# The wait for finished stores moves from TensorE to GpSimd, and TensorE's and ScalarE's attention loops are written out

## The chip, the core and the metric

The kernel runs on one NeuronCore of one Trainium2 chip, as one program. The metric is the device time of one execution, in microseconds; the time of a kernel is the median of its runs. Five engines run a program of their own each: TensorE (PE, with its weight loads PEld), VectorE (DVE), ScalarE (ACT), GpSimd (POOL) and SyncE (SP, which here only issues transfers). They wait for each other by semaphores.

## The reference

A graph network of four layers on 3125 nodes of 256 features and 100,000 edges, sorted by destination:

```
h = relu(layernorm(x));  x = x + segment_sum(edge_weight[:, None] * h[dst], src)                # L0
h = relu(layernorm(x));  x = x + GATv2 -> batch norm -> PReLU -> GATv2 -> batch norm, residual  # L1
h = relu(layernorm(x));  x = x + sigmoid(GAT with 4 heads (h))                                  # L2
h = relu(layernorm(x));  x = x + relu(GCN(h) @ W.T + b)                                         # L3
```

Each attention layer takes a softmax over the edges of each destination: logits of an edge come from its two ends (GATv2: `leaky_relu(xl[src] + xr[dst] + eattr @ We) @ att`), then `out[dst] += alpha * h[src]`.

## The kernel before, in words

The program is a row of stages with a barrier of all engines between them: constants, a list of steps, **the building stage** (`build_matrices`, L575), the dense sum of L0 and of the GCN's counts (`spmm_dense`, L764), then for each of the two GATv2 layers node products, **an attention loop** (`gatv2_loop`, L932) and a batch norm, then the GAT's node products and **its attention loop** (`gat_loop`, L1149), and two stages of the GCN.

**The building stage** turns the sorted edge list into a matrix in memory. It makes 1440 steps. Each takes up to 128 edges that belong to one group of five destination nodes and adds, for them, 125 rows (five destinations by 25 blocks of nodes) of 264 columns: weights, counts and edge attributes. A turn is 32 steps, and GpSimd, ScalarE and TensorE work on four steps at a time (`t4`).

- ScalarE (L637) makes one-hot rows in two activations: `distance` (L638, line L641 runs once a step) and `place` (L644, L648, once in four steps), into a ring `rhs` of four buffers, and every eighth row choice (L653, L659).
- GpSimd (L623, `weigh` L627) waits for ScalarE's `placed`, copies the attributes (L630) and multiplies by the weights (L631).
- TensorE (L664, `multiply` L676) waits for both, and for VectorE's `keyed` and `done`, and multiplies (L689) into one of four PSUM banks.
- VectorE (L695) makes the other row choices (`pick_rows`, L700) and `add` (L705) adds the product to the kept rows: place `u` of a ring `kept` of 32 places gets the place before it, times `same` (zero where a new group begins), plus the product. It raises `done`.
- SyncE (L593) makes the 640 stores, one for each group of destinations. `store` (L606) waits until the store four before it has landed (`stored[q]`), then until VectorE's `done` has reached the step that finished this group (L610, a number loaded into a register), then issues two transfers (L612) from the place of the ring (another register). `stores_of` (L597) loads 16 steps and 16 places for 16 stores (L600). SyncE's and VectorE's programs are written out, with `straight`.
- The ring of 32 places can be written again only where its stores have landed. TensorE waits for that: `room_of` (L665, L668) loads, once a turn of 32 steps, two times four counts (the landed stores that steps 0 and 16 of the turn need, computed in an earlier stage), and `multiply` waits at these two points for all four `stored`. So a product that would be added to a taken place isn't made.

**The attention loops** take the edges in 220 groups of 512, ten groups a turn. SyncE loads the lists, GpSimd gathers the source rows with four indirect transfers a group into a ring of ten buffers (L982, L1206): the gathers of group t wait until group t - 10 has been summed (`group_sum`). TensorE, ScalarE and VectorE work on each group in stages, each so many groups behind the first (`mix` 1 behind, `sum_group` 4 behind in GATv2 and 8 behind in GAT). TensorE needs the block of nodes of each group as a register, for the address of an operand (`blocks_on`, L132, load in L135).

Two helpers order the stages of an engine. `pipelined` (L93) writes the first turn out, makes a loop in the program for the other 21 turns, whose waits count with the loop's register, and writes the rest out; at the start of a turn it loads the block numbers of ten groups and of the groups still on their way (14 in GATv2, 18 in GAT). `straight` (L119) writes all groups out, with constants in all waits, and loads ten block numbers for ten groups. In the attention loops SyncE, GpSimd and VectorE use `straight`, ScalarE (L1100, L1381) and TensorE (L1145, L1448) use `pipelined`. In the building stage GpSimd (L634), ScalarE (L661) and TensorE (L692) use `pipelined`.

A load of registers can add a check at run time that each value lies within its stated bounds. Every load of the kernel before names a reason to leave it out (`skip_runtime_bounds_check_because`).

Of the kernel before, what the change touches and what calls it, by code (L numbers as in the profile page):

```python
# [68 lines left out]
def flat(ap):  # L69
    return ap.rearrange("p a c -> p (a c)")  # L70
# [504 lines left out]
def build_matrices(nc, m, a, name):  # L575

    with stage_of(nc, name) as (st, block):
# [14 lines left out]
        @block.sync  # L592
        def _(sp):  # L593
            for q in range(4):
                sp.sem_inc(stored[q], 32)

            def stores_of(first, n, turn):  # L597
                got = []
                for r, (least, most) in enumerate(((1, STEPS), (0, HELD - 1))):
                    _, values = nc.values_load_multi_w_load_instructions(  # L600
                        t["stores"][r][:, bass.ds(first, n)], engines=[mybir.EngineType.SP], min_val=least, max_val=most,
                        skip_runtime_bounds_check_because="a step is at most the last one, a place of the ring below its length")
                    got.append(values)
                return list(zip(*got))

            def store(k, u, turn, of):  # L606
                steps, place = of
                q = u % 4
                sp.wait_ge(stored[q], 32 * nth(u, turn, 4, KU))
                sp.wait_ge(done, steps)  # L610
                for lo, hi in ((0, SPLIT), (SPLIT, SROWS)):
                    sp.dma_start(t["pairs"][k * SROWS + lo:k * SROWS + hi, :], kept[lo:hi, bass.ds(place, 1), :].rearrange(  # L612
                        "p s c -> p (s c)")).then_inc(stored[q], 16)
                if k % 8 == 7 and k // 8 < len(rows):
                    sp.dma_start(*rows[k // 8]).then_inc(rows_read, 16)

            straight([(0, store)], stores_of, NSUB, KU)
            for q in range(4):
                sp.wait_ge(stored[q], 32 * (NSUB // 4 + 1))
            sp.wait_ge(rows_read, 16 * len(rows))  # L620

        @block.gpsimd
        def _(pool):  # L623
            nc.gpsimd.memset(kept[:, :, EXTRA + 3:AW], 0.0).then_inc(cleared, 1)
            nc.gpsimd.memset(kept[:, HELD - 1, 0:EXTRA + 3], 0.0).then_inc(cleared, 1)  # L625

            def weigh(t4, u, turn, of):  # L627
                q = u % 4
                pool.wait_ge(placed, t4 + 1)
                nc.gpsimd.tensor_copy(rhs[q][:, :, EXTRA:EXTRA + 3], t["attr"][:, bass.ds(t4 * 4, 4), :]).then_inc(carried, 1)  # L630
                nc.gpsimd.tensor_tensor(rhs[q][:, :, P:2 * P], rhs[q][:, :, 0:P], last(t["weight"][:, bass.ds(t4 * 4, 4)], P),  # L631
                                        ALU.mult).then_inc(weighed, 1)

            pipelined(pool, [(0, weigh)], None, STEPS // 4, SU // 4)  # L634

        @block.scalar
        def _(act):  # L637
# [24 lines left out]

        @block.tensor
        def _(pe):  # L664
            def room_of(first, n, turn):  # L665
                got = [None] * n
                if not isinstance(turn, int):
                    _, values = nc.values_load_multi_w_load_instructions(  # L668
                        flat(t["room_needed"][:, bass.ds(turn * (SU // PAUSE), SU // PAUSE), :]),
                        engines=[mybir.EngineType.PE], min_val=32, max_val=32 * (NSUB // 4 + 1),  # L670
                        skip_runtime_bounds_check_because="32 for each store and 32 more, so it is positive")
                    for k in range(SU // PAUSE):
                        got[k * PAUSE // 4] = values[4 * k:4 * k + 4]
                return got

            def multiply(t4, u, turn, of):  # L676
                if of is not None:
                    for q in range(4):
                        pe.wait_ge(stored[q], of[q])
                pe.wait_ge(carried, t4 + 1)  # L680
                pe.wait_ge(weighed, t4 + 1)
                for j in range(4):
# [6 lines left out]
                    nc.tensor.matmul(m.ps[j][:, 0:EXTRA + 3], pick[(u * 4 + j) % 8], rhs[u % 4][:, j, :],  # L689
                                     start=True, stop=True).then_inc(product, 1)  # L690

            pipelined(pe, [(0, multiply)], room_of, STEPS // 4, SU // 4)  # L692

        @block.vector
        def _(dve):  # L695
# [236 lines left out]
def gatv2_loop(nc, m, name, table, c):  # L932
# [7 lines left out]
    with stage_of(nc, name) as (st, block):  # L940
# [126 lines left out]
        def _(act):  # L1067
# [29 lines left out]
                act.wait_ge(dropped, t + 1)  # L1097
                nc.scalar.activation(m.less[r][:, 0:1], m.drop[:, 0:1], ACT.Exp).then_inc(shrink, 1)

            pipelined(act, [(3, copy_turned), (4, copy_weights), (0, place), (1, mask), (3, exponentials)])  # L1100

        @block.tensor
        def _(pe):
# [32 lines left out]
            def sum_group(t, u, turn, b):  # L1136
# [3 lines left out]
                for j in range(T):  # L1140
# [1 line left out]
                                          start=(j == 0), stop=(j == T - 1))  # L1142
                mm.then_inc(group_sum, 1)

            pipelined(pe, [(3, turn_parts), (4, flip), (3, show_logits), (1, mix), (4, sum_group)],  # L1145
                      blocks_on(nc, m, mybir.EngineType.PE))


def gat_loop(nc, m, name, table):  # L1149
# [8 lines left out]
    with stage_of(nc, name) as (st, block):  # L1158
# [184 lines left out]
        def _(act):  # L1343
# [34 lines left out]
                act.wait_ge(dropped, t + 1)  # L1378
                nc.scalar.activation(m.less[r][:, 0:H], m.drop[:, 0:H], ACT.Exp).then_inc(shrink, 1)

            pipelined(act, [(4, copy_turned), (7, choose), (8, weigh), (6, shrinkage), (1, mask), (7, exponentials)])  # L1381

        @block.tensor
        def _(pe):
# [24 lines left out]
            def show_first(t, u, turn, b):  # L1409
                pe.wait_ge(masked, t + 1)  # L1410
                pe.wait_ge(copied, t + 1)
                if not isinstance(t, int) or t >= 1:
                    pe.wait_ge(seen, 2 * t - 1)
                show_heads(u, (0, 1))

# [22 lines left out]
            def mix(t, u, turn, b):  # L1438
# [4 lines left out]
                for j in range(T):  # L1443
# [1 line left out]
                                          blk(m.adst3, b, 0, 3 * H), start=True, stop=True)  # L1445
                mm.then_inc(mixed, 1)

            pipelined(pe, [(1, mix), (6, bring_top), (6, flip), (4, show_first), (4, show_last), (3, turn_parts),  # L1448
                           (8, sum_group)],
                      blocks_on(nc, m, mybir.EngineType.PE))  # L1450

# [563 lines left out]
```

## Time and profile before

| | before |
|---|---|
| median of 3 runs | 6481.76 us (6479.65 to 6489.50) |
| span of the profiled execution | 6476.5 us |
| building stage | 92 to 1031 us |
| first GATv2 loop | 1406 to 2885 us |
| second GATv2 loop | 3020 to 4508 us |
| GAT loop | 4629 to 6155 us |

The profiled execution is one run of the program; its span, from the first to the last instruction, is what all rows of the trace are counted in, and it is 5.3 us shorter than the median of the runs. In the rows, times are us from the span's start unless marked ns, L12 is line 12 of the kernel, and a "q" behind an engine's name is its instruction queue, where register, wait and transfer-issuing instructions stand. Names of tiles are those of the memory, which stages share: `xr` is the ring of kept rows in the building stage, `zs`, `ohT` and `off` are its four `rhs` buffers, `gath` and `prob` also hold its tables. "[3.16 <-remote]" says how long the engine was idle before, and what ended that.

### The profile page before, as it was taken

What the parts mean: (1) busy time and instruction counts of PE and PEld (TensorE: products, weight loads), DVE (VectorE), ACT (ScalarE), POOL (GpSimd) and SP (SyncE); (2) the same over time, 40 slices, a digit from 0 to 9 for tenths busy, and PEclk for the clock granted to TensorE, in tenths of its full rate; (3) what the DMA queues carried; (4) which work ended last, traced back from release to release, by engine and by line L of the source; (5) the groups of instructions that cost most, each with busy time, mean ns of one, the idle gap of its engine ahead of it and who ended that gap; (6) DMA issues with size and microseconds to landing.
All of it is one profiled execution on the core that took longest, in us unless ns stands there. A gap on an engine that the chain in (4) does not pass through costs nothing. (4 is left out here: it accounts for less than half of the span.)

```text
span 6476.5 us, 112764 instructions
## 1 busy us (share of the span) xinstructions
PE 4962.1 (77%) x28202; PEld 3616.4 (56%) x28559; DVE 4612.1 (71%) x17132; ACT 3308.1 (51%) x8567; POOL 3157.0 (49%) x3441
## 2 busy tenths in 40 slices
PE   4999999957777877784777777778377666667799
PEld 2444446835555655562656555556255555555588
DVE  8999993446777777775777677777477777777721
ACT  5888882025555555542555555555255555555520
POOL 2444446625555555532555555563255555555400
PEclk9999999979999999997999999999699999999999
DMA  2233347834444444422444444442233333333264
GB/s 57 62 90 103 114 119 262 308 96 99 105 103 106 105 106 106 107 64 64 104 102 105 104 102 105 105 107 66 65 98 100 101 101 102 101 100 101 74 161 115
DMA packets 606518, 695.46 MB, mean 107 GB/s; under 512 B 243043, under 2 KB 512656, under 8 KB 599802
## 3 DMA queue, kind: packets, MB, share of 16 engines
q0 software_dynamic: 128832, 362.75, 22.4%
q1 hardware_dynamic: 477370, 329.75, 18.5%
q14 instruction: 270, 2.21, 0.1%
q8 instruction: 46, 0.75, 0.0%
HBM read 589.91 MB, written 102.19 MB: 107 GB/s over the span
## 5 line engine op out<-in xcount | busy, mean ns | idle before, releaser
L982 POOL DMA_INDIRECT gath<-table,src_col x880 | 845.4, 961 | 892.0 <-issue 623.6
L982 POOL DMA_INDIRECT h<-table,src_col x880 | 840.7, 955 | 584.4 <-issue 584.4
L1121 PE MATMUL psum<-xr 128*128 x3520 | 1040.5, 398 | 36.1 <-ACT xr L1083 18.8
L1070 ACT CAST rows<-psum 128x128 bf16<-128x128 f32 x440 | 116.7, 265 | 1200.9 <-remote 762.6
L705 DVE SCALAR_TENSOR_TENSOR xr<-xr,gath,psum 128x259 f32<-128x259 f32 x1440 | 685.8, 476 | 27.1 <-PE psum L689 5.7
L1206 POOL DMA_INDIRECT gath<-table,src_col x440 | 423.3, 962 | 498.6 <-issue 335.1
L1121 PEld LDWEIGHTS psum<-xr 128*128 128x128 f32 x3520 | 550.5, 197 | 203.0 <-issue 54.3
L1007 DVE TENSOR_REDUCE seen<-psum 128x1 f32<-128x512 f32 x440 | 303.6, 690 | 496.2 <-PE psum L1132 357.4
L1001 DVE SCALAR_TENSOR_TENSOR zs<-zs,mean 128x256 f32<-128x256 f32 x1760 | 649.6, 423 | 0.0
L1206 POOL DMA_INDIRECT h<-table,src_col x440 | 421.9, 959 | 298.8 <-issue 298.8
L1122 PE MATMUL psum<-We,eaT 128*128 128x256 bf16 x1760 | 489.4, 278 | 0.0
L1141 PE MATMUL psum<-gath,prob 128*128 128x257 f32 x1760 | 432.9, 390 | 61.1 <-DVE acc L1053 52.5
L641 ACT ACTIVATE xr<-irow,gath 128x128 f32<-128x128 f32 x1440 | 457.3, 388 | 32.3 <-ACT zs L648 6.9
L1141 PE MATMUL psum<-h,prob 128*128 128x257 f32 x1760 | 430.0, 388 | 56.7 <-DVE acc L1053 37.0
L689 PE MATMUL psum<-zs,locrow 128*128 128x259 f32 x1440 | 414.4, 415 | 67.0 <-POOL zs L631 22.1
L1132 PE MATMUL psum<-rows,tilesel 128*128 128x128 bf16 x1760 | 175.0, 223 | 352.0 <-ACT rows L1070 298.1
L737 PE MATMUL psum<-h,xr 128*128 128x256 f32 x1900 | 420.1, 381 | 22.9 <-ACT h L281 13.1
L700 DVE TENSOR_SCALAR locrow<-psum,acc 128x128 f32<-128x128 f32 x1260 | 434.0, 345 | 0.3 <-POOL xr L625 0.3
L994 DVE TENSOR_TENSOR zs<-psum,gath 128x1024 f32<-128x1024 f32 x220 | 269.4, 1224 | 231.3 <-remote 156.2
L1141 PEld LDWEIGHTS psum<-gath,prob 128*128 128x128 f32 x1760 | 324.2, 194 | 141.9 <-issue 87.1
L1141 PEld LDWEIGHTS psum<-h,prob 128*128 128x128 f32 x1760 | 322.0, 193 | 133.2 <-issue 74.6
L737 PEld LDWEIGHTS psum<-h,xr 128*128 128x128 f32 x1900 | 363.7, 191 | 52.8 <-issue 1.1
(330 smaller groups left out, 11867.1 us busy)
## 6 DMA issues: line engine op xcount, KB each, us to landing
locrow<-g_locb SPq DMA_DIRECT2D x660, 128.0 KB
pairs<-xr SPq DMA_DIRECT2D x640, 115.5 KB
xr<-pairs SPq DMA_DIRECT2D x13, 1716.0 KB
gath<-table,src_col POOLq DMA_INDIRECT x1320
h<-table,src_col POOLq DMA_INDIRECT x1320
xr<-pairs SPq DMA_DIRECT2D x25, 832.0 KB
acc<-pairs SPq DMA_DIRECT2D x12, 1716.0 KB
xr<-pairs SPq DMA_DIRECT2D x13, 1584.0 KB
```

The source lines that it names most:

```text
L641: ins = nc.scalar.activation(gap[u % 2][:, j, :], m.irow[:, :], ACT.Abs, bias=col(t["low"], t4 * 4 + j))
L689: nc.tensor.matmul(m.ps[j][:, 0:EXTRA + 3], pick[(u * 4 + j) % 8], rhs[u % 4][:, j, :], start=True, stop=True).then_inc(product, 1)
L700: nc.vector.tensor_scalar(pick[u % 8], numbers, t["key"][:, g:g + 1], None, ALU.is_equal).then_inc(keyed, 1)
L705: nc.vector.scalar_tensor_tensor(kept[:, u, 0:EXTRA + 3], kept[:, (u - 1) % HELD, 0:EXTRA + 3], t["same"][:, g:g + 1], m.ps[u % 4][:, 0:EX ...
L737: mm = nc.tensor.matmul(sums_of(m, half, hb), lhs(i, hb), m.h[:, db, :], start=False, stop=(db == NB - 1 and (hb % 2 == 1 or hb == n - 1)))
L982: pool.indirect_dma_start(m.gath[r][:, j, :], None, table, bass.IndirectOffsetOnAxis(m.src_col[r][:, j:j + 1], 0)).then_inc(gathered[r], 16)
L1001: ins = nc.vector.scalar_tensor_tensor(m.zs[q][:, j, :], m.zs[q][:, j, :], 0.0, m.att_relu[:, :], ALU.max, ALU.mult, accum_out=m.dots[:, j ...
L1007: nc.vector.tensor_reduce(m.seen[:, 0:1], shown_ps[:, :], AX.X, ALU.max).then_inc(seen, 1)
L1121: nc.tensor.matmul(zb[q][:, j, :], m.hot[r][:, j, :], blk(m.xr, b, 0, D), start=True, stop=False)
L1122: mm = nc.tensor.matmul(zb[q][:, j, :], m.eaT[r][:, e], m.We12[c][:, :], start=False, stop=True)
L1141: mm = nc.tensor.matmul(sum_ps[:, 0:WA], m.prob[:, 0, j * P:(j + 1) * P], m.gath[u % RG][:, j, 0:WA], start=(j == 0), stop=(j == T - 1))
L1206: pool.indirect_dma_start(m.gath[r][:, j, :], None, table, bass.IndirectOffsetOnAxis(m.src_col[r][:, j:j + 1], 0)).then_inc(gathered[r], 16)
```

## The change

In the building stage the wait for room moves, with its load of counts, from TensorE's `multiply` to GpSimd's `weigh`, in front of the wait for `placed`. On GpSimd the load doesn't leave out the bounds check. SyncE's load of steps doesn't leave it out any more either; that of the places still does. In the three attention loops TensorE's and ScalarE's programs are ordered by `straight`. The last edit makes a test simpler that `straight` doesn't need. All of the diff:

```
@@ -595,13 +595,12 @@
                 sp.sem_inc(stored[q], 32)
 
             def stores_of(first, n, turn):
-                got = []
-                for r, (least, most) in enumerate(((1, STEPS), (0, HELD - 1))):
-                    _, values = nc.values_load_multi_w_load_instructions(
-                        t["stores"][r][:, bass.ds(first, n)], engines=[mybir.EngineType.SP], min_val=least, max_val=most,
-                        skip_runtime_bounds_check_because="a step is at most the last one, a place of the ring below its length")
-                    got.append(values)
-                return list(zip(*got))
+                _, steps = nc.values_load_multi_w_load_instructions(
+                    t["stores"][0][:, bass.ds(first, n)], engines=[mybir.EngineType.SP], min_val=1, max_val=STEPS)
+                _, places = nc.values_load_multi_w_load_instructions(
+                    t["stores"][1][:, bass.ds(first, n)], engines=[mybir.EngineType.SP], min_val=0, max_val=HELD - 1,
+                    skip_runtime_bounds_check_because="a place of the ring is below its length")
+                return list(zip(steps, places))
 
             def store(k, u, turn, of):
                 steps, place = of
@@ -624,14 +623,27 @@
             nc.gpsimd.memset(kept[:, :, EXTRA + 3:AW], 0.0).then_inc(cleared, 1)
             nc.gpsimd.memset(kept[:, HELD - 1, 0:EXTRA + 3], 0.0).then_inc(cleared, 1)
 
+            def room_of(first, n, turn):
+                got = [None] * n
+                if not isinstance(turn, int):
+                    _, values = nc.values_load_multi_w_load_instructions(
+                        flat(t["room_needed"][:, bass.ds(turn * (SU // PAUSE), SU // PAUSE), :]),
+                        engines=[mybir.EngineType.Pool], min_val=32, max_val=32 * (NSUB // 4 + 1))
+                    for k in range(SU // PAUSE):
+                        got[k * PAUSE // 4] = values[4 * k:4 * k + 4]
+                return got
+
             def weigh(t4, u, turn, of):
                 q = u % 4
+                if of is not None:
+                    for k in range(4):
+                        pool.wait_ge(stored[k], of[k])
                 pool.wait_ge(placed, t4 + 1)
                 nc.gpsimd.tensor_copy(rhs[q][:, :, EXTRA:EXTRA + 3], t["attr"][:, bass.ds(t4 * 4, 4), :]).then_inc(carried, 1)
                 nc.gpsimd.tensor_tensor(rhs[q][:, :, P:2 * P], rhs[q][:, :, 0:P], last(t["weight"][:, bass.ds(t4 * 4, 4)], P),
                                         ALU.mult).then_inc(weighed, 1)
 
-            pipelined(pool, [(0, weigh)], None, STEPS // 4, SU // 4)
+            pipelined(pool, [(0, weigh)], room_of, STEPS // 4, SU // 4)
 
         @block.scalar
         def _(act):
@@ -662,21 +674,7 @@
 
         @block.tensor
         def _(pe):
-            def room_of(first, n, turn):
-                got = [None] * n
-                if not isinstance(turn, int):
-                    _, values = nc.values_load_multi_w_load_instructions(
-                        flat(t["room_needed"][:, bass.ds(turn * (SU // PAUSE), SU // PAUSE), :]),
-                        engines=[mybir.EngineType.PE], min_val=32, max_val=32 * (NSUB // 4 + 1),
-                        skip_runtime_bounds_check_because="32 for each store and 32 more, so it is positive")
-                    for k in range(SU // PAUSE):
-                        got[k * PAUSE // 4] = values[4 * k:4 * k + 4]
-                return got
-
             def multiply(t4, u, turn, of):
-                if of is not None:
-                    for q in range(4):
-                        pe.wait_ge(stored[q], of[q])
                 pe.wait_ge(carried, t4 + 1)
                 pe.wait_ge(weighed, t4 + 1)
                 for j in range(4):
@@ -689,7 +687,7 @@
                     nc.tensor.matmul(m.ps[j][:, 0:EXTRA + 3], pick[(u * 4 + j) % 8], rhs[u % 4][:, j, :],
                                      start=True, stop=True).then_inc(product, 1)
 
-            pipelined(pe, [(0, multiply)], room_of, STEPS // 4, SU // 4)
+            pipelined(pe, [(0, multiply)], None, STEPS // 4, SU // 4)
 
         @block.vector
         def _(dve):
@@ -1097,7 +1095,7 @@
                 act.wait_ge(dropped, t + 1)
                 nc.scalar.activation(m.less[r][:, 0:1], m.drop[:, 0:1], ACT.Exp).then_inc(shrink, 1)
 
-            pipelined(act, [(3, copy_turned), (4, copy_weights), (0, place), (1, mask), (3, exponentials)])
+            straight([(3, copy_turned), (4, copy_weights), (0, place), (1, mask), (3, exponentials)])
 
         @block.tensor
         def _(pe):
@@ -1142,7 +1140,7 @@
                                           start=(j == 0), stop=(j == T - 1))
                 mm.then_inc(group_sum, 1)
 
-            pipelined(pe, [(3, turn_parts), (4, flip), (3, show_logits), (1, mix), (4, sum_group)],
+            straight([(3, turn_parts), (4, flip), (3, show_logits), (1, mix), (4, sum_group)],
                       blocks_on(nc, m, mybir.EngineType.PE))
 
 
@@ -1378,7 +1376,7 @@
                 act.wait_ge(dropped, t + 1)
                 nc.scalar.activation(m.less[r][:, 0:H], m.drop[:, 0:H], ACT.Exp).then_inc(shrink, 1)
 
-            pipelined(act, [(4, copy_turned), (7, choose), (8, weigh), (6, shrinkage), (1, mask), (7, exponentials)])
+            straight([(4, copy_turned), (7, choose), (8, weigh), (6, shrinkage), (1, mask), (7, exponentials)])
 
         @block.tensor
         def _(pe):
@@ -1409,7 +1407,7 @@
             def show_first(t, u, turn, b):
                 pe.wait_ge(masked, t + 1)
                 pe.wait_ge(copied, t + 1)
-                if not isinstance(t, int) or t >= 1:
+                if t >= 1:
                     pe.wait_ge(seen, 2 * t - 1)
                 show_heads(u, (0, 1))
 
@@ -1445,7 +1443,7 @@
                                           blk(m.adst3, b, 0, 3 * H), start=True, stop=True)
                 mm.then_inc(mixed, 1)
 
-            pipelined(pe, [(1, mix), (6, bring_top), (6, flip), (4, show_first), (4, show_last), (3, turn_parts),
+            straight([(1, mix), (6, bring_top), (6, flip), (4, show_first), (4, show_last), (3, turn_parts),
                            (8, sum_group)],
                       blocks_on(nc, m, mybir.EngineType.PE))
```

## Rows read from the trace of the kernel before

**Rows 1.** The page: span, then each engine: busy us, share, instructions

```profile
span 6476.5 us, 112764 instructions
...
PE 4962.1 (77%) x28202; PEld 3616.4 (56%) x28559; DVE 4612.1 (71%) x17132; ACT 3308.1 (51%) x8567; POOL 3157.0 (49%) x3441
```

**Rows 2.** Stretches: length, busy us (count) of PE PEld DVE ACT POOL, clock, DMA

```profile
92.00:1031.00 939.00, 873.41 (x2880) 450.69 (x2880) 911.39 (x2695) 784.71 (x2153) 426.72 (x720) 1.00 0.32 93
...
1406.00:2885.00 1479.00, 1136.23 (x6468) 860.99 (x6579) 1033.19 (x4393) 759.27 (x1538) 844.59 (x880) 0.96 0.44 103
...
4629.00:6155.00 1526.00, 1029.85 (x8888) 794.47 (x9020) 1145.29 (x4403) 793.78 (x2862) 845.20 (x880) 0.91 0.38 98
```

**Rows 3.** Groups by line, VectorE, building stage: busy us, mean ns, idle before

```profile
L705 DVE SCALAR_TENSOR_TENSOR xr<-xr,gath,psum 128x259 f32<-128x259 f32 x1440 | 685.8, 476 | 27.1 <-PE psum L689 5.7 <-issue 2.2
```

**Rows 4.** Waits of GpSimd, building stage: us in total, times, longest

```profile
POOL zs L630 <- ACT zs L648: 256.2, 180, 2.6
POOL ohT L630 <- ACT ohT L648: 173.4, 90, 2.2
POOL off L630 <- ACT off L648: 75.6, 89, 0.9
```

**Rows 5.** Timeline of SyncE's queue: start us, length us, line, operation, count

```profile
996.06 15.00 SPq L612 DMA_DIRECT2D pairs<-xr  x32
...
1013.51 15.41 SPq L612 DMA_DIRECT2D pairs<-xr  x32
...
1031.16 0.85 SPq L800 DMA_DIRECT2D xr<-pairs  x2
```

**Rows 6.** SyncE's store by source: count, ns min/median/max, first and last start

```profile
L610 SPq EVENT_SEMAPHORE  x640: 17/17/17, 116.8 to 1028.0; - x160
...
L612 SPq FUSED_REGOPS  x1280: 46/46/55, 116.9 to 1028.5; - x183
L612 SPq DMA_DIRECT2D pairs<-xr x1280: 304/311/1124, 117.0 to 1028.6; - x183
```

**Rows 7.** Transfers issued in 92:515 and in 92:643

```profile
pairs<-xr SPq DMA_DIRECT2D x200, 115.5 KB
...
pairs<-xr SPq DMA_DIRECT2D x300, 115.5 KB
```

**Rows 8.** Timeline of GpSimd, first loop, 2055:2073 [idle before, releaser]

```profile
2058.27 0.94 POOL L982 DMA_INDIRECT h<-table,src_col  x1 [1.87 <-issue]
...
2064.78 0.94 POOL L982 DMA_INDIRECT gath<-table,src_col  x1 [1.83 <-issue]
```

**Rows 9.** Timeline of ScalarE where the first loop ends, 2862:2878

```profile
2865.05 0.27 ACT L1070 CAST rows<-psum 128x128 bf16<-128x128 f32 x1 [1.31 <-PE psum L1106]
...
2870.04 0.27 ACT L1070 CAST rows<-psum 128x128 bf16<-128x128 f32 x1 [1.31 <-PE psum L1106]
```

**Rows 10.** The room's register load on TensorE by source, columns of rows 6

```profile
L668 PEldq TENSOR_LOAD <-gath x44: 587/644/839, 114.6 to 1006.4; - x44
```

**Rows 11.** Waits of TensorE, first loop, 1560:2880, columns of rows 4

```profile
PE psum L1106 <- issue: 17.4, 10, 2.1
PE psum L1130 <- issue: 6.4, 10, 1.4
```

**Rows 12.** Timeline of ScalarE, first loop, 2005:2058

```profile
2024.87 0.27 ACT L1070 CAST rows<-psum 128x128 bf16<-128x128 f32 x1 [3.14 <-remote]
...
2031.44 0.27 ACT L1070 CAST rows<-psum 128x128 bf16<-128x128 f32 x1 [3.16 <-PE psum L1106]
...
2037.96 0.27 ACT L1070 CAST rows<-psum 128x128 bf16<-128x128 f32 x1 [2.75 <-remote]
```

**Rows 13.** Queues: TensorE's instructions on the page, then in 1038:1310 (packets, MB, share)

```profile
q8 instruction: 46, 0.75, 0.0%
...
q8 instruction: 10, 0.16, 0.2%
```

**Rows 14.** Queues in 1560:2880: the only instruction queue there

```profile
q14 instruction: 56, 0.46, 0.1%
```

## The prediction, made before the changed kernel was built

> **What bounds the kernel now.** I read the page first: no engine is busy for more than 77% of the span [rows 1], so shares decide nothing here and each stage has a limit of its own. The times of all engines by stage come next [rows 2]. The change touches four stages: the building stage, 92 to 1031 us, and the three attention loops, at about 1406, 3020 and 4629.
>
> In the **building stage** VectorE works 911.4 of 939.0 us, and its adds wait for TensorE only 5.7 us in all [rows 2, 3]. It sets the pace of one step in 0.652 us (939 by 1440). GpSimd, at work for 427 us of it [rows 2], waits 256 + 173 + 76 = 505 us for ScalarE [rows 4]. SyncE stores finished destination rows, two transfers for each of 640 stores. The end of the stage is not VectorE's: the stores are issued up to 1013.51 + 15.41 = 1028.92 us, and the next stage's first load follows at 1031.16 [rows 5]. That queue is full by then. Two runs of 16 stores begin at 996.06 and 1013.51, so 16 stores cost 17.45 us, 1.091 each: 15.00 us of issuing, and 2.45 in which the two register loads of 16 values stand [rows 5]. Over the later part the kernel asks for hardly less: 300 stores are issued by 643 us and the 340 others after it, 1028.9 - 643 = 386 us, 1.135 each [rows 7]. SyncE has about 4% to spare there, and at the very end none.
>
> In the **loops** GpSimd's gathers set the pace. The first of a group's four gathers starts after a pause of 1.8 to 1.9 us; two such begin at 2058.27 and 2064.78, 6.51 apart [rows 8], and ScalarE's casts, one a group, come as far apart [rows 12]. Where no gathers are left, the same work of TensorE, ScalarE and VectorE takes 2870.04 - 2865.05 = 4.99 us a group [rows 9]. So these three have 1.5 us of slack in each group that the gathers hold.
>
> **The change part by part.**
>
> *Range check on SyncE's steps.* Of 640 stores each now has its step checked. No check is in the trace, so it is bounded by SyncE's other small instructions. A store issues two register operations of 46 ns, two transfers of 311 and two waits of 17 [rows 6], 748 ns together; 15.00 us by 16 is 938 ns, so the six cost 32 ns each beside their own duration. A register operation then costs 78 ns and a wait-like instruction 49. I take one register operation that forms the condition, and one checking instruction halfway between the two, 64 ns: 0.142 us for each value. The low end is one instruction of 49 ns; the high end is three register operations, 0.234. A gain is excluded: they are added to a queue that has no room at its end. All 16 come in front of the next 16 stores, so a store costs 1.091 + 0.142 = 1.233 us. From store 300 on that is 643 + 340 x 1.233 = 1062 us, against 1028.9 now: **+33 us**. (From store 200, issued by 515: 515 + 440 x 1.233 = 1058, no later [rows 7].) At the low end the queue just keeps up: 643 + 340 x 1.140 = 1031, +2. At the high end it starts earlier: 515 + 440 x 1.325 = 1098, +69. Behind SyncE stands all that follows: the next stage loads the stored rows.
>
> *The wait for room moves from TensorE to GpSimd.* TensorE loses 44 register loads of 0.644 us [rows 10] and 352 waits. VectorE waited for TensorE 5.7 us in all [rows 3], so nothing is gained. GpSimd takes the same load and eight checked values once in 32 steps: 0.644 + 8 x 0.142 = 1.8 us per 20.9 us, against 505 by 45 = 11 us in the same time in which it waits for ScalarE [rows 4]. The price is 0 while that cover is there. Queued behind the wait are GpSimd's copy and product for four steps; TensorE's four products wait for those, and VectorE for them. The wait is taken earlier than before, by GpSimd's lead. While stores are quick that costs nothing; once SyncE lags, VectorE will be held now and then, but these holds lie inside the time that SyncE has already lost, since its queue never runs empty. They are not added. If they stood alone: one landing (1028.92 to 1031.16, 2.2 us) at each of the last ten or so pauses, at most +22.
>
> *Written-out programs in the loops.* At the end of a turn of ten groups TensorE branches and loads 14 block numbers (18 in the third loop); afterwards it loads ten, and has no branch. In 1560 to 2880, 20 turns, the gaps in which its first matmuls of a turn wait for nothing but issue sum to 17.4 + 6.4 = 23.8 us, 1.2 a turn [rows 11]. What they cost is read at ScalarE's casts of 2024.87, 2031.44 and 2037.96 [rows 12]. The first interval has a turn's start in it and is 6.57 us, the next 6.52: 0.05 us of the gap is left. Over 63 turns that is 3 us; I take **-2 us**, since not every turn shows it. ScalarE loads nothing; its branch is hidden alike. Bounds: 23.8 x 66/20 = 79 us gained if each gap counted (66 turns in three loops); a loss could come only from fetching the longer program, the third rival.
>
> By the trace, written-out code comes in without a stall: the next stage, written out, fetched ten pieces of TensorE's program in 1038 to 1310 [rows 13], and no row of that stage has TensorE waiting for issue. In the loop 1560 to 2880 TensorE fetched none: only the other engines' instruction queue is listed [rows 14]. By the Trainium skill (Runtime: NRT & Kernel Launch, Instruction fetch mechanics) a taken branch whose target lies outside the window that is held costs a fetch before work goes on, which is its reason to prefer unrolling. Here the missing fetches say that the branch finds its target.
>
> The moved sum: 33 + 0 - 2 = **+31 us**. It is made on a span of 6476.5 us; the median of the runs, 6481.8, stands 5.3 above it, the time around the span. So 6481.8 + 31 = 6513.
>
> **The rivals.**
>
> *The checks cost nothing* (not issued in the built program, or so short that SyncE's remaining 4% holds them). For it: no check is seen in the trace, so none may ever be. Against: the code asks for them. Then 0 to +2 and -2: 6480 to 6482.
>
> *The turn's start is on the path* (the faster side). Place: TensorE's first matmuls of each turn. Price: the 79 us of gaps. It decides as soon as a group with the gap in it is longer than its neighbours. For it: 1.2 us a turn stand there for nothing else. Against: 6.57 against 6.52 us [rows 12]. It gives 6513 - 77 = 6436, or about 6403 with checks that cost nothing. The rule of the Trainium skill on taken branches (Runtime: NRT & Kernel Launch, Instruction fetch mechanics) would lead the same way, to 6436, if TensorE fetched at them; no row shows that it does.
>
> *Fetching the written-out programs stalls TensorE.* The loops' turns then come from memory like the stages around them. Of 56,761 matmuls and weight loads [rows 1] the loops hold twice 13,047 and once 17,908, 44,002, and the rolled building stage 5,760 [rows 2]; the 6,999 others came in 46 pieces with the rolled programs [rows 13], so 44,000 more need at most 290. I take 200. A piece that is late costs a landing, 2.2 us by the last store's [rows 5], less the 1.5 us of slack: 200 x 0.7 = +140, with the rest 6653. Against: ten pieces came in the next stage without a wait.
>
> **How the numbers follow.** Forecast 0.62, checks for nothing 0.18, turn's start on the path 0.14, stalls and any other much slower course 0.06. A measurement of this kernel can tell about 0.2% (13 us) from no change. Faster by more than that is the turn's start alone: 0.14. Within it: checks for nothing, and the lowest part of the forecast's bounds (+2 to +13), 0.20. Slower: 0.66. The forecast's own bounds are 6482 + 0 to 6482 + 67; the range adds the free checks below and a few us for holds at GpSimd above: 6476 to 6560. It leaves out the turn's start and the stalls, 0.2 together.
>
> **What the changed kernel's profile would show.** Right: register operations and a checking instruction on SyncE in front of each 16 stores, 16 stores at 19.7 us instead of 17.45 from the middle of the stage on, the last store near 1062, VectorE's waits in the last third grown to the same sum; GpSimd with a load once in 32 steps; casts still 6.5 us apart, TensorE's gaps of 1.2 us gone from the turns and TensorE's instruction queue busy inside the loops. Wrong: if 16 stores still take 17.5 us, the checks are free; if groups across turns shrink below 6.4 us while gathers run, the turn's start was on the path; if gathers or TensorE stand idle where pieces of program arrive, it stalls; and if VectorE waits for GpSimd from the middle of the stage on while SyncE has spare time, the moved wait itself was mispriced.

## The result, and the profile after

The changed kernel takes 6533.7 us (median of 4 runs, 6518.2 to 6535.4), the kernel before 6483.4 (4 runs): a ratio of 1.0072, 95% interval 1.0058 to 1.0087, or 38 to 56 us more. The profiled execution spans 6533.6 us, 57.1 more than that of before. Its page shows the span and TensorE's instruction queue, 214 packets for 46:

```profile
span 6533.6 us, 112163 instructions
...
q8 instruction: 214, 3.51, 0.2%
```

The time is divided in the same two places that the prediction looked at, with other sizes. From the span's start to the start of the last store: 1028.6 us before, 1113.7 after, **+85**. In the three loops, each from its first gather to the end of its last sum: 1485.6 + 1493.5 + 1523.5 = 4502.7 us before, 1473.7 + 1478.7 + 1519.3 = 4471.7 after, **-31**. All else makes up the remaining +3.

**The building stage.** SyncE's lines by source [answering rows 6] now have one register operation and one check in front of each step:

```profile
L598 SPq FUSED_REGOPS  x640: 147/147/187, 90.8 to 1097.2; - x160
L598 SPq SEQ_ASSERT  x640: 18/18/37, 91.0 to 1097.4; - x160
L598 SPq TENSOR_LOAD <-prob x40: 1156/1221/1387, 89.6 to 1092.2; - x40
...
L611 SPq FUSED_REGOPS  x1280: 46/46/56, 116.3 to 1113.6; - x183
L611 SPq DMA_DIRECT2D pairs<-xr x1280: 304/311/1546, 116.4 to 1113.7; - x183
```

The check itself is 18 ns; the operation that forms its condition is 147, three times the 46 of the store's own. Two runs of 16 stores in SyncE's timeline, and the next stage's first load [rows 5]:

```profile
1011.58 14.98 SPq L611 DMA_DIRECT2D pairs<-xr  x32
...
1033.37 14.98 SPq L611 DMA_DIRECT2D pairs<-xr  x32
...
1118.00 0.85 SPq L798 DMA_DIRECT2D xr<-pairs  x2
```

The 16 stores themselves take 14.98 us, as before (15.00). But from 1011.58 to 1033.37 is 21.79 us, where before it was 17.45: 4.34 more, 0.271 for each checked value. From the 14th run of 16 on (529 us) SyncE's cycles are 21.5 to 22.1 us each up to the end, so its queue is full for the rest of the stage. TensorE's granted clock falls as well, but later: it is 1.00 from 300 to 530 us, as before, 0.96 from 530 to 700 and 0.88 from 850 to 1000, an average of stretches at its two levels, 2.4 and 1.2 GHz. TensorE is busy for 118 of these last 150 us, where it was busy for 140 before. The clock doesn't set the end, since SyncE's queue goes from one instruction to the next without a pause by then. The waits of VectorE and of GpSimd [rows 3, 4]:

```profile
DVE xr L703 <- PE psum L687: 82.2, 42, 5.9
...
POOL zs L642 <- DMA pairs<-xr: 267.6, 51, 12.4
POOL zs L642 <- ACT zs L660: 154.3, 99, 6.5
POOL ohT L642 <- ACT ohT L660: 115.6, 67, 2.2
POOL off L642 <- ACT off L660: 58.0, 69, 0.9
```

VectorE now waits 82 us, and GpSimd 268 us for landed stores (`DMA pairs<-xr`). That looks like the moved wait at work as the cause, and it is what the experiments have to judge: SyncE is late with the stores, and GpSimd only passes that on.

**The loops.** TensorE's gaps at the start of a turn [rows 11] are nearly gone, 23.8 us then and 6.0 now over the same 1320 us, though its program is fetched all along (51 pieces in 1000 us of the GAT loop, where there were none):

```profile
PE psum L1104 <- issue: 3.1, 6, 0.6
PE psum L1128 <- issue: 2.9, 5, 0.6
...
q8 instruction: 51, 0.84, 0.3%
```

The view behind [rows 11] has one more row of this kind, for the group sum, whose end lets the gathers go on. It shrank too, first before, then after:

```profile
PE psum L1141 <- issue: 18.0, 15, 3.5
...
PE psum L1139 <- issue: 10.2, 11, 2.5
```

### The profile page after: what moved, and what is told of

It reads as the page before. It is cut to its first block and busy times, and to the rows that moved or that the text cites. A ratio compares the mean times of both kernels' runs of the same rounds, so it can differ in the third digit from the quotient of the medians.

```text
span 6533.6 us, 112163 instructions
## 1 busy us (share of the span) xinstructions
PE 4991.3 (76%) x28188; PEld 3639.1 (56%) x28558; DVE 4608.6 (71%) x17132; ACT 3312.4 (51%) x8567; POOL 3155.9 (48%) x3442
## 5 line engine op out<-in xcount | busy, mean ns | idle before, releaser
L703 DVE SCALAR_TENSOR_TENSOR xr<-xr,gath,psum 128x259 f32<-128x259 f32 x1440 | 685.8, 476 | 108.0 <-PE psum L687 82.2
L687 PE MATMUL psum<-zs,locrow 128*128 128x259 f32 x1440 | 468.1, 452 | 117.0 <-POOL zs L642 94.3
L687 PEld LDWEIGHTS psum<-zs,locrow 128*128 128x128 f32 x1440 | 261.0, 210 | 321.1 <-issue 161.6
```

The costliest lines, as they stand in the source:

```text
L703: nc.vector.scalar_tensor_tensor(kept[:, u, 0:EXTRA + 3], kept[:, (u - 1) % HELD, 0:EXTRA + 3], t["same"][:, g:g + 1], m.ps[u % 4][:, 0:EX ...
```

## The experiments

Theory S: the checks on SyncE's queue set the end of the building stage. Rival W: the moved wait costs it. For the loops, theory L: writing out gains some 30 us; against it the prediction's 2 us. Most runs undo or vary one part of the changed kernel; runs 7 and 9 build on run 5, runs 11 and 12 on run 1. "Last store" is the start of the last store's transfer; "loops" is the sum defined above, both from the profiled execution. Medians stand beside the kernel before in the same series (6480.1 us for 1 to 4, 6484.4 for 5 to 8, 6473.4 for 9 to 12).

| run | median us | ratio to before (95%) | last store | loops |
|---|---|---|---|---|
| before | | | 1028.6 | 4502.7 |
| changed | 6533.7 | 1.0072 (1.0058 to 1.0087) | 1113.7 | 4471.7 |
| 1 maximum for the check | 6438.5 | 0.9931 (0.9906 to 0.9956) | 1032.2 | 4457.9 |
| 2 both checked | 6678.4 | 1.0307 (1.0271 to 1.0343) | 1261.3 | 4474.8 |
| 3 wait on TensorE | 6596.6 | 1.0188 (1.0147 to 1.0230) | 1191.9 | 4458.7 |
| 4 loops rolled | 6558.0 | 1.0128 (1.0099 to 1.0157) | 1114.6 | 4501.9 |
| 5 TensorE rolled | 6563.3 | 1.0122 (1.0087 to 1.0158) | 1113.9 | 4498.2 |
| 6 ScalarE rolled | 6532.9 | 1.0084 (1.0057 to 1.0110) | 1113.3 | 4450.2 |
| 7 double load | 6589.8 | 1.0156 (1.0120 to 1.0192) | 1137.8 | 4506.5 |
| 8 one transfer | 6614.2 | 1.0191 (1.0156 to 1.0226) | 1205.5 | 4481.5 |
| 9 turns of 20 | 6560.0 | 1.0150 (1.0116 to 1.0184) | 1114.6 | 4502.4 |
| 10 register waits | 6583.4 | 1.0183 (1.0148 to 1.0219) | 1114.8 | 4519.9 |
| 11 maximum everywhere | 6461.5 | 0.9980 (0.9955 to 1.0005) | 1031.5 | 4449.2 |
| 12 maximum, wait on TensorE | 6460.7 | 0.9985 (0.9960 to 1.0009) | 1038.9 | 4470.5 |

### 1. A maximum in place of SyncE's check

```diff
-    t["stores"][0][:, bass.ds(first, n)], engines=[mybir.EngineType.SP], min_val=1, max_val=STEPS)
+    t["stores"][0][:, bass.ds(first, n)], engines=[mybir.EngineType.SP])
...
-    sp.wait_ge(done, steps)
+    sp.wait_ge(done, smax(steps, 0))
```

> SyncE bounds each step from below by a maximum with 0, one register operation in front of the wait, instead of the range check of 0.252 us (147 ns of register operation and the check). Theory S (the checks on SyncE's queue set the stage's end): a store costs 1.091 + about 0.09 = 1.18 us, 643 + 340 x 1.18 = 1044 us for the last store instead of 1114, and the time falls by some 70 to about 6465 us. Rival W (the wait for finished stores on GpSimd costs the time itself): the last store stays behind 1090 us and the time above 6510 us.

The last store comes at 1032.2 us and the kernel takes 6438.5 us, faster than both. SyncE's line of the maximum, the waits of GpSimd and VectorE in the stage, and the next stage's first load (its source row's first start):

```profile
L610 SPq ALU_OP  x640: 33/33/55, 92.1 to 1031.6; - x160
...
POOL zs L643 <- DMA pairs<-xr: 116.0, 44, 8.5
...
DVE xr L704 <- PE psum L688: 10.0, 9, 3.7
...
L799 SPq DMA_DIRECT2D xr<-pairs x26: 337/338/426, 1035.5 to 1297.1; - x26
```

One operation of 33 ns for each step stands where 147 + 18 stood. GpSimd still waits 116 us for landed stores, in 44 of its waits, and VectorE loses 10.0 us for it, against 82.2: rival W falls. The maximum was even cheaper than expected: the last nine cycles of 16 stores take 18.1 us on average, against 17.7 in the kernel before, so some 0.025 us more for each store.

### 2. Both values checked

```diff
-    engines=[mybir.EngineType.SP], min_val=0, max_val=HELD - 1,
-    skip_runtime_bounds_check_because="a place of the ring is below its length")
+    engines=[mybir.EngineType.SP], min_val=0, max_val=HELD - 1)
```

> SyncE's 640 places are checked as well, so a store carries two checks of 0.252 us. Theory S: 1.091 + 0.504 = 1.595 us a store, the queue is full from about store 100 (issued by 365 us) on, 365 + 540 x 1.595 = 1226 us for the last store, 112 later than in the changed kernel, about 6645 us in all. Rival W: GpSimd's wait is as it was, so less than 30 us more, under 6565 us.

The second set of checks on SyncE, and the next stage's first load:

```profile
L600 SPq FUSED_REGOPS  x640: 147/147/152, 96.3 to 1245.8; - x160
L600 SPq SEQ_ASSERT  x640: 18/18/18, 96.5 to 1246.0; - x160
...
L797 SPq DMA_DIRECT2D xr<-pairs x26: 337/338/426, 1265.5 to 1527.2; - x26
```

16 stores take 25.84 us, 8.39 more than the 17.45 of before for 32 checks: 0.262 each. The last store is 148 us later than with one set, and the time follows. That is more than the 112 expected, since 0.26 to 0.27 and not 0.252 is what a check takes from the queue, and the queue is full from earlier on. Theory S, for the second time.

### 3. The wait for stores back on TensorE

```diff
-    pipelined(pool, [(0, weigh)], room_of, STEPS // 4, SU // 4)
+    pipelined(pool, [(0, weigh)], None, STEPS // 4, SU // 4)
...
+    engines=[mybir.EngineType.PE], min_val=32, max_val=32 * (NSUB // 4 + 1))
...
-    pipelined(pe, [(0, multiply)], None, STEPS // 4, SU // 4)
+    pipelined(pe, [(0, multiply)], room_of, STEPS // 4, SU // 4)
```

> The wait for finished stores, with its checked load, goes back to TensorE; SyncE's checks and the written-out loops stay. Theory S: nothing changes, the last store at 1114 us within 5 us and the time at 6534 us within 10. Rival W: what the wait on GpSimd costs comes back, the time falls below 6510 us.

Neither theory expected this: 78 us later still. TensorE's load and checks, VectorE's wait for TensorE up to 500 us, where SyncE isn't yet late, and the next stage's first load:

```profile
L667 PEldq FUSED_REGOPS  x352: 146/146/165, 115.4 to 1161.8; - x176
L667 PEldq SEQ_ASSERT  x352: 18/18/28, 115.7 to 1162.0; - x176
L667 PEldq TENSOR_LOAD <-gath x44: 588/592/889, 114.6 to 1159.1; - x44
...
DVE xr L703 <- PE psum L687: 47.8, 27, 3.7
...
L798 SPq DMA_DIRECT2D xr<-pairs x26: 337/338/426, 1194.8 to 1456.3; - x26
```

The changed kernel's wait over the same stretch:

```profile
DVE xr L703 <- PE psum L687: 4.2, 2, 3.7
```

So eight checked values and their load, 8 x 0.25 + 0.59 = 2.6 us in front of every 32 steps' first matmul, are on the path on TensorE: 47.8 us lost before 500 us against 4.2 on GpSimd (store 100 was issued at 408 us, against 368). Sixteen of these waits last 2.1 to 2.9 us each, for 17 loads up to there. Moving the wait didn't cost; it is what hides its checks. Run 12 tests this without checks.

### 4 to 6. Which engine's loops

```diff
-    straight([(3, copy_turned), (4, copy_weights), (0, place), (1, mask), (3, exponentials)])
+    pipelined(act, [(3, copy_turned), (4, copy_weights), (0, place), (1, mask), (3, exponentials)])
...
-    straight([(3, turn_parts), (4, flip), (3, show_logits), (1, mix), (4, sum_group)],
+    pipelined(pe, [(3, turn_parts), (4, flip), (3, show_logits), (1, mix), (4, sum_group)],
```

and the same in the GAT loop; run 5 has only TensorE's edits, run 6 only ScalarE's.

> TensorE's and ScalarE's programs of the three attention loops are rolled again; the building stage stays as changed. Theory L (writing the programs out gains in the loops, 57 us longer in all though the building stage's last store is 85 us later): 28 us come back, about 6562 us. The prediction's step (a gain of 2 us): about 6536 us, and the 28 us are the spread of single executions.

> TensorE's loops are rolled again, ScalarE's stay written out. In the traces so far the gathers of the three loops span 4367 to 4370 us with both rolled and 4319 to 4336 with both written out. Theory T (what is gained is TensorE's turn start, its branch and its load of block numbers): all of it comes back, 4368 us in the loops, about 6560 us in all. Rival A (ScalarE's written-out program brings the gain): 4330 us and about 6535.

> ScalarE's loops are rolled again, TensorE's stay written out. Theory T: the loops stay at about 4330 us and the time at about 6535. Rival A: 4368 us in the loops and about 6560 us in all.

With both rolled, the loops are back at 4501.9 us and the time stands 77.9 us above the kernel before, against 50.3 for the changed one, each in its own series: 28 us. TensorE alone rolled gives the same (4498.2, and 78.9 us above the kernel before), ScalarE alone none of it (4450.2, and 48.5). Theory L holds, and the gain is TensorE's. Over the profiled executions of runs 1 to 8 and of the two kernels, four with TensorE rolled lie between 4498 and 4507 us and six written out between 4450 and 4482, 36 us apart in their means.

### 7. Twice the load at a turn's start

```diff
         of = load(i * unroll - deepest, unroll + deepest, i)
+        of = load(i * unroll - deepest, unroll + deepest, i)
```

> TensorE's loops are rolled, ScalarE's written out, and each turn of `pipelined` loads its block numbers twice (the first set is not used): some 2.3 us more at each of TensorE's 42 turn starts in the GATv2 loops and 3 us at the 21 of the GAT, 160 us in all. Theory T: what is added at the turn start is seen for a good part, as about half of the present gaps (79 us by the prediction's bound, about 40 gained) is: 50 to 160 us more than with one load. Rival V (the gain comes from waits that are constants instead of register sums, in every group): less than 15 us more.

TensorE's second load isn't in the built program, GpSimd's checked load of the building stage, which uses the same helper, is. TensorE's loads of block numbers (69, as before) and GpSimd's operations and loads (704 and 88, twice those of the changed kernel):

```profile
L136 PEldq TENSOR_LOAD <-tab x69: 344/1604/4306, 1512.7 to 6228.5; - x69
...
L630 POOLq FUSED_REGOPS  x704: 147/147/179, 110.0 to 1106.3; - x176
L630 POOLq TENSOR_LOAD <-gath x88: 562/567/847, 109.1 to 1103.9; - x88
```

So the run says nothing on the turn's start; its loops, 4506.5 us, are a second look at run 5. What it does show: with 16 checked values once in 32 steps on GpSimd the last store comes at 1137.8 us instead of 1113.9. The cover over GpSimd's checks ends somewhere between 2.6 and 5.2 us a turn, though GpSimd waits 11 us a turn in the kernel before [rows 4].

### 8. One transfer a store

```diff
-    for lo, hi in ((0, SPLIT), (SPLIT, SROWS)):
+    for lo, hi in ((0, SROWS),):
```

with counts of 16 a store in place of 32.

> The changed kernel with one transfer of 125 rows for a store instead of two of 112 and 13; all checks stay, the counts of landed stores are 16 a store instead of 32. Theory S (the length of SyncE's program for a store is the cause, not the check's place in the chain): a store costs 1.343 - 0.44 = 0.90 us, the queue keeps up again, the last store is issued by about 1032 us, and the time is about 6452 us, below both kernels. A rival by which a check delays a store's start wherever it stands: 16 checks are 4 us late each time, the last store stays behind 1060 and the time above 6480. If one transfer of 125 rows lands much later than two, GpSimd's waits grow and the stage is longer than 1060 as well, with SyncE's queue idle in between.

A miss, by the third course that was named. SyncE's transfer is shorter to issue, 257 ns, but GpSimd waits 417 us for landed stores:

```profile
L611 SPq DMA_DIRECT2D pairs<-xr x640: 256/257/574, 117.3 to 1205.5; - x160
...
POOL zs L642 <- DMA pairs<-xr: 416.9, 62, 12.6
```

The packets of a store mostly take 1.2 to 1.4 us (store 300: 684.68 to 686.07) where those of two transfers mostly took 0.68 to 0.75 (652.14 to 652.88), and 16 stores 24.2 to 25.3 us. By the Trainium skill (DMA: Bandwidth & Descriptors, Why a DMA increments its semaphore by 16 and not by 1) a transfer uses the largest number of engines up to 16 that divides its outer size. For 125 rows that is 5, for 112 it is 16. An estimate from that page and the packets' median of some 53 ns, 125 x 53 / 5 = 1.3 us, agrees with the trace, in which five packets are under way at once for more than half of the time that any is. The split into 112 and 13 rows is what SyncE's second issue buys. So run 8 doesn't test theory S.

### 9 and 10. The turn's start or the register sums

```diff
-    blocks_on(nc, m, mybir.EngineType.PE))
+    blocks_on(nc, m, mybir.EngineType.PE), NG, 2 * U)
```

```diff
-    pe.wait_ge(placed, t + 1)
+    pe.wait_ge(placed, (b.with_bounds(max_val=63) & 32) + (t + 1))
```

The first is run 9 (on run 5), the second run 10 (on the changed kernel), there also for `parts`, `copied`, `weights` and their like in the GAT loop.

> TensorE's loops are rolled with turns of 20 groups instead of 10: half the branches and turn starts, the same sums in registers for every wait; ScalarE's stay written out. The steadiest measure so far is 200 groups of the GAT loop between their first gathers: 1340.5 to 1341.2 us wherever TensorE was rolled, 1332.3 to 1334.5 wherever it was written out. Theory B (the branch and what stands around it at a turn start is what costs): about half comes back, 1337 us there, about 4348 for the gathers of the three loops. Rival V (the register sums of the waits, in every group): 1341 and about 4366.

> TensorE's loops stay written out without a branch, but four waits of each group (placed, copied, parts or top_parts, weights) are made against a register again: the block's number with 32 masked out, which is zero, plus the constant. Rival V: the loops lose what was gained, 1339 to 1341 us for the 200 groups of the GAT loop, about 4365 for the three loops, some 6565 us in all. Theory B: 1333, about 4330, 6534 us.

Here and in runs 11 and 12 the 200 GAT groups with TensorE written out took 1320.0 to 1322.6 us, not 1333, so these four are compared among themselves: written out, 4449.2 and 4470.5 us in the loops (runs 11 and 12).

Run 10 takes 4519.9, some 60 more, nearly all of it in the two GATv2 loops (1505.1 and 1504.7, against 1463.8 and 1479.5 in run 11, 1501.4 and 1461.2 in run 12). One written-out loop of run 12 is nearly as long, so the loops alone don't decide it. The medians do: less the difference of the last stores, run 10 lies 39 us above run 11 and 47 above run 12, and each of its three executions lies above all ten of either. TensorE's register operations that it adds are two a group, 36 ns each, in front of the first matmuls:

```profile
L1115 PEldq ALU_OP  x880: 36/36/38, 1490.1 to 4604.0; - x176
```

The rolled GATv2 loops have 1.4 a group that the written-out ones lack (420 at L1117, 126 at L1105 and L1110 and 84 of the 315 at L145 for 440 groups, counted in the trace of before). So register sums added to the written-out GATv2 loops cost as much as writing out gained there, or more, and rival V is possible. Why they cost isn't shown: the median interval between the first gathers of two groups is 6.48 us in run 10 and 6.46 to 6.48 in runs 11 and 12, and what is added lies in more groups of over 8 us, 24 a loop against 18.5, spread over all places of the turn. In the GAT loop run 10 changes nothing much (1510.1 against 1505.9 and 1507.9).

That the gain itself comes from such sums in every group is another matter, and the traces of the two kernels and of runs 1 to 8 speak against it. With groups counted from 0, interval 7 of a turn runs from the first gather of group 7 of the ten to that of group 8. In the GATv2 loops it is longer than 8 us in 22 of 168 turns with TensorE rolled, and in 1 of 252 written out; its mean differs by 0.52 us, 11 of the 16 us that a loop gains. It comes soon after the turn's start on TensorE, which sums group 10 i - 4 first and so releases the gathers of group 10 i + 6. One such interval of the kernel before:

```profile
3389.24 0.95 POOL L982 DMA_INDIRECT h<-table,src_col  x1 [0.30 <-issue]
...
3400.68 0.94 POOL L982 DMA_INDIRECT h<-table,src_col  x1 [6.74 <-issue]
```

The typical group is the same, a median of 6.53 to 6.54 us rolled and 6.52 to 6.53 written out. In the GAT loop, where the turn's start releases the gathers of group 10 i + 2, intervals 0 to 2 hold 5.8 of the 8.0 us by which the gathers move. A gain tied to a place in the turn points at what TensorE does once a turn.

Run 9 failed as a test of halves: in the GAT loop a turn of 20 groups has one whose first gather starts 8.82 us after the last, with 6.6 to 6.9 around it:

```profile
5386.09 0.95 POOL L1204 DMA_INDIRECT gath<-table,src_col  x1 [1.83 <-issue]
5392.97 0.94 POOL L1204 DMA_INDIRECT gath<-table,src_col  x1 [2.13 <-issue]
5401.79 0.94 POOL L1204 DMA_INDIRECT gath<-table,src_col  x1 [4.05 <-issue]
5408.37 0.94 POOL L1204 DMA_INDIRECT gath<-table,src_col  x1 [1.84 <-issue]
...
L105 PEldq COMPARE_BRANCH  x74: 76/208/4678, 135.1 to 6197.4; - x74
...
q8 instruction: 66, 1.08, 0.4%
```

TensorE's branch there takes up to 4.68 us, and 66 pieces of its program are fetched in 1000 us. With turns of ten, in run 5, no piece is fetched in that stretch, and the longest branch is 0.24 us:

```profile
L105 PEldq COMPARE_BRANCH  x107: 76/208/237, 135.4 to 6190.9; - x107
```

That is the rule of the Trainium skill (Runtime: NRT & Kernel Launch, Instruction fetch mechanics) seen at work: a turn too long to be held, and a taken branch that waits for a fetch. With ten groups a turn the target is held, and the rule doesn't bite, as the prediction said. The window of two pages of 256 instructions that this section of the Trainium skill gives is smaller than what is held here, and the measurement decides: a turn of 20 GATv2 groups has some 1300 instructions from branch to branch in the trace and fetches nothing, one of 20 GAT groups has some 1800. In the GATv2 loops run 9 takes 1482.8 and 1488.3 us, within what the written-out ones spread over (1461.2 to 1501.4), so it doesn't halve anything there either.

### 11 and 12. Without any check, and both places of the wait

```diff
-    pool.wait_ge(stored[k], of[k])
+    pool.wait_ge(stored[k], smax(of[k], 0))
```

on run 1 (run 11); the same with the wait on TensorE (run 12).

> As the run with a maximum on SyncE (6438 us), and GpSimd's eight counts a turn are bounded by a maximum with 0 too. Theory S: GpSimd's checks were hidden, so the same within 10 us, the last store at about 1030 us. If GpSimd's checks cost part of the 3.6 us by which the last store still lay behind that of the kernel before, these come back, no more.

> Bounds by maximum on both, and the wait for finished stores back on TensorE. In the run with the checked load on TensorE the last store came at 1192 us instead of 1114. Theory M (it was the check on TensorE's queue, eight of 0.252 us in front of its matmuls, with little lead over VectorE): without checks TensorE does it as in the kernel before, last store at 1033 us or less, time within 15 us of 6438. Rival P (with SyncE this full the wait is worth more on GpSimd, checks or not): the last store later than 1050, the time above 6455 us.

Last stores: 1032.2 us with GpSimd's checks (run 1), 1031.5 without (run 11), 1038.9 with the wait on TensorE and no check (run 12). GpSimd's checks cost 0.7 us in these two executions. Without checks the wait on TensorE costs 7 us, more than theory M's 1033 allows but far from the 78 of run 3: that was the checks. (Run 12 has no checks on SyncE either, but the loss of run 3 begins before SyncE is late.) In time, runs 11 and 12 aren't told apart from each other, nor from the kernel before of their series, whose 19 runs spread from 6444 to 6507 us; run 1's 0.7% gain was clear in its own series. Both miss the times that were expected of them, about 6438 us, by 23. Run 11 differs from run 1 by GpSimd's checks alone and shows 0.2% where run 1 showed 0.7, so how much run 1's version gains over the kernel before isn't settled. It bounds the steps from below alone.

## Why the prediction was right, and which terms were not

The time, 6533.7 us, lies in the range, and the direction and the place were as forecast: SyncE's checks, through a queue that was full at its end. The sum, +31 against a measured +47 (38 to 56; both by the ratio), hides two errors of opposite signs: the building stage cost 85 us where 33 were forecast, more than the high end of 69, and the loops gained some 30 where 2 were. That the time lies well inside the range is partly luck. Without the loops' gain it would have stood close to the upper bound of 6560 us or above it: run 4 measured 6558.0, and 85 less 2 on 6483.4 is 6566.

- **The price of a check** was the mis-sized term: 0.142 us forecast, high end 0.234, measured 0.271. The forecast took the condition as one register operation like the store's, 46 ns; it lasts 147. With 0.271 in the forecast's own formula, 515 + 440 x (1.091 + 0.271) = 1114 us against 1113.7 measured: the formula holds, with store 200 in place of the main forecast's 300 as the point from which the queue is full.
- **Holds at GpSimd lie inside SyncE's lost time**: right. VectorE's 82 us of waits are the 85 by which SyncE is late, and they go with the check (run 1), not with the wait.
- **The moved wait costs 0**: right for the changed kernel (0.7 us between runs 1 and 11, and 4.2 us of VectorE's waits up to 500 us). But the reason was loose. The cover isn't the 11 us that GpSimd waits in a turn: 5.2 us of load and checks instead of 2.6 already cost 24 us (run 7). And "nothing is gained" on TensorE holds only without checks: with them, TensorE pays 78 us (run 3).
- **The written-out loops, -2 us**: wrong; -31 in the profiled execution, 28 between run 4 and the changed kernel. The step that failed is the reading of one pair of casts (6.57 and 6.52 us) as the price of all turns. Most turns of a GATv2 loop are like that one, but about one in eight has a group of over 8 us at the place shown above when rolled, and a single turn can't show that. The rival that put 79 us on the turn's start had the side right and, as far as the places in the turn show it, the place; its price was about twice what the loops differ by, 36 us. The forecast also left out the register sums in each group's waits. Run 10 shows that such sums can cost as much in GATv2, not that they did.
- **Fetching doesn't stall**: right. 214 pieces came in, and groups became no slower.

**Still open:** which part of a turn's start costs, the branch, the longer load of block numbers or the register sums made once a turn; why it shows in few turns of GATv2 and in nearly all of GAT; and whether the sums in each group have a share in GATv2.

## What to carry to other kernels

A range check of a loaded register is an instruction pair on the queue of the engine that loads it, and costs a quarter of a microsecond a value wherever that queue is the bound: put such loads on an engine with spare time and a lead over the others, or bound the value by a cheaper operation. A queue that is 96% full has little room for "small" instructions: once it is full, its end moves by the price of each. Here 640 checks of 0.27 us are 173 us of queue, and the end moved by 85: the first 200 checks fell into idle time, and the other 440 first used up the slack that was left. Before pricing a turn's start by one turn, average over many, place by place; and before lengthening a turn, look whether its program is still held.

## What the runs showed of the hardware

- A register operation that forms a range condition takes 146 to 147 ns on SyncE, GpSimd and TensorE alike, the check 18, both together 0.25 to 0.27 us of SyncE's queue; a maximum with a constant takes 33 (SyncE, run 1).
- A rolled TensorE loop of ten GAT groups branches in 0.2 us (run 5); one of 20 takes up to 4.68 and fetches its program anew, 66 pieces in 1000 us, 2.2 us more for a group in the rows shown (run 9).
- One transfer of 125 rows of 1056 bytes mostly moves in 1.2 to 1.4 us (run 8), the same rows as 112 and 13 in 0.68 to 0.75 (the changed kernel).
